# Gated cross-attention with mixture of experts: query squares as two fp16 halves, and other places for roots and layer norms

### What is the reference?

```python
def rmsnorm(x, g, eps=1e-5):
    return x * jax.lax.rsqrt(jnp.mean(jnp.square(x), -1, keepdims=True) + eps) * g

h = _layernorm(x)
q = rmsnorm((h @ Wq).reshape(B, Sq, H, D), gq)
k = rmsnorm((ctx @ Wk).reshape(B, Skv, H, D), gk)
v = (ctx @ Wv).reshape(B, Skv, H, D)
p = softmax(einsum('bqhd,bkhd->bhqk', q, k) / sqrt(D))
x = x + tanh(g_xattn) * einsum('bhqk,bkhd->bqhd', p, v).reshape(B, Sq, H * D) @ Wo
h = _layernorm(x)
x = x + tanh(g_ffn) * ffn(h)      # top-1 router over 8 experts, and a shared expert
```

### What does the change do?

Four things. (1) ScalarE squares the queries (scaled by 0.25) twice, as fp32 and as fp16; GpSimd subtracts the two for a low half; TensorE sums both halves with an fp16 column of ones, as two fp16 matmuls for one fp32 matmul, and step `U` stands behind `N1`, as the last of a head. (2) The query roots of a pair of heads are made one period ahead of the pair's first head, in odd heads, where it was two ahead, in even heads, and their means (`W`) stand behind `T0`. (3) The next batch's token statistics and norms stand between the adding of a head (`A`) and `T3`, one head earlier for statistics and roots. (4) In the last batch the finished tokens' statistics are taken batch by batch, their roots go to GpSimd (they were a chain of VectorE operations in head 11), and their norms are two in each of heads 6 to 13, where they were four in each of heads 12 to 15.

```diff
-    PE_STEPS = "S2 {0} Q S3 V D0 D1 S4 D2 D3 {1} D4 S5 D5 D6 D7 P S6 {2} D8 D9 S7 D10 U {3} D11 D12 N0 N1 {4}"
+    PE_STEPS = "S2 {0} Q S3 V D0 D1 S4 D2 D3 {1} D4 S5 D5 D6 D7 P S6 {2} D8 D9 S7 D10 {3} D11 D12 N0 N1 U {4}"
-    DVE_STEPS = "T0 O D T1 {0} M0 L E T2 {1} F A T3 {2} M1 W {3} {4}"
+    DVE_STEPS = "T0 W O D T1 {0} M0 L E T2 {1} F A Y T3 {2} M1 {3} {4}"
-    STATS_AT, ROOTS_AT, NORM_AT, LOAD_AT, STORE_AT = 8, 9, 10, 13, 14
+    STATS_AT, ROOTS_AT, NORM_AT, LOAD_AT, STORE_AT = 7, 8, 10, 13, 14
...
+            def query_squares(b, h):
+                n = b * H + h
+                pool.wait_ge(q_sq_s, n + 1)
+                pool.wait_ge(rq_ps, n + 2)
+                pool.wait_ge(q_sq_hi, n + 1)
+                pool.sem_inc(paced_pool, 1)
+                pool.tensor_tensor(q_sq16[:, 1, :], q_sq[:, :], q_sq16[:, 0, :], ALU.subtract).then_inc(q_sq_lo, 1)
+
+            def finished_roots():
+                pool.wait_ge(f_var, 1)
+                v, y, t = (lnr[:, i, 0:NT - QT] for i in range(3))
+                root(pool, Chain(pool, f_root_chain), v, y, t, y).then_inc(f_root, 1)
...
-                if h % 2 == 0 and there(b, h, 2):
-                    query_norms(*at(b, h, 2))
+                if h % 2 and there(b, h, 1):
+                    query_norms(*at(b, h, 1))
...
+                if is_batch(b, B - 1) and h == 5:
+                    finished_roots()
                 for part in range(2):
                     if prepares(b + 1) and h == KEY_NORMS_AT[part]:
-                        key_norms(b + 1, part)
+                        key_norms(b + 1, part, lambda: query_squares(*at(b, h, 4)))
...
+                if there(b, h, 4) and not (prepares(b + 1) and not is_batch(b, -1) and h in KEY_NORMS_AT):
+                    query_squares(*at(b, h, 4))
...
                 pe.wait_ge(qp_lo_s, n + 1)
-                pe.sem_inc(paced_pe, 1)
+                pe.wait_ge(q_sq_lo, n + 1)
                 for t in range(QT):
-                    m = pe.matmul(SUM_PS[:, 2 * t + u:2 * t + u + 1], q_sq[:, u, t * P:(t + 1) * P], one_col[:, 0:1],
-                                  start=True, stop=True)
+                    sums, tokens = SUM_PS[:, 2 * t + u:2 * t + u + 1], slice(t * P, (t + 1) * P)
+                    pe.matmul(sums, q_sq16[:, 0, tokens], one_col[:, 0:1], start=True, stop=False)
+                    m = pe.matmul(sums, q_sq16[:, 1, tokens], one_col[:, 0:1], start=False, stop=True)
                 m.then_inc(rq_ps, 1)
...
-                act.activation(q_sq[:, u, :], Q_BANK[:, 0:SQ], ACT.Square).then_inc(q_sq_s, 1)
+                act.activation(q_sq[:, :], Q_BANK[:, 0:SQ], ACT.Square, scale=Q_SCALE).then_inc(q_sq_s, 1)
+                act.activation(q_sq16[:, 0, :], Q_BANK[:, 0:SQ], ACT.Square, scale=Q_SCALE).then_inc(q_sq_hi, 1)
...
-            def last_batch(h):
-
-                per = -(-(NT - QT) // 7)
-                if 4 <= h < 11:
-                    ln_stat(range(per * (h - 4), min(per * (h - 3), NT - QT)))
-                elif h == 11:
-                    ln_aggregate(range(NT - QT))
-                    dve.wait_ge(ln_aggr, NT - QT)
-                    token_rsqrt(0, NT - QT)
-                elif 12 <= h < 16:
-                    for t in range(4 * (h - 12), min(4 * (h - 11), NT - QT)):
+            def finished_tokens(b, h):
+
+                done = range((b - 1) * QT, b * QT)
+                if h == (14 if b < B - 1 else 3):
+                    ln_stat(done)
+                if h == (15 if b < B - 1 else 4):
+                    ln_aggregate(done)
+                if b == B - 1 and h == 5:
+                    dve.wait_ge(ln_aggr, NT - QT)
+                    dve.tensor_scalar(lnr[:, 0, 0:NT - QT], mv[:, 0:NT - QT, 1], EPS, None, ALU.add).then_inc(f_var, 1)
+                if b == B - 1 and h == 6:
+                    dve.wait_ge(f_root, 1)
+                if b == B - 1 and 6 <= h < 14:
+                    for t in NORM_ORDER[2 * (h - 6):2 * (h - 5)]:
                         token_norm(t)
+
+            def between_scores(b, h):
+                if h == STATS_AT and prepares(b + 1):
+                    tokens_stats(b + 1)
+                if h == NORM_AT and prepares(b + 1):
+                    tokens_norm(b + 1)
+                if 1 <= b < B:
+                    finished_tokens(b, h)
...
-                    elif kind == "W" and h % 2 == 0 and there(b, h, 2):
-                        query_means(*at(b, h, 2))
+                    elif kind == "W" and h % 2 and there(b, h, 1):
+                        query_means(*at(b, h, 1))
+                    elif kind == "Y":
+                        between_scores(b, h)
...
-                if h == STATS_AT and prepares(b + 1):
-                    tokens_stats(b + 1)
-                if h == NORM_AT and prepares(b + 1):
-                    tokens_norm(b + 1)
...
-                if is_batch(b, B - 1):
-                    last_batch(h)
```

More of the change, by code:

```diff
@@ L122, in flamingo_layer @@
     P_SCALE = 1024.0
+    Q_SCALE = 0.25
     LN_P_SCALE = 6.931471805599453
@@ L182, in flamingo_layer @@
         xmv = sb("xmv", [P, 2, QT, 2], F32)
-        one_col = sb("one_col", [P, 2], F32)
+        one_col = sb("one_col", [P, 4], F16)
         gates = sb("gates", [P, 4], F32)
@@ L208, in flamingo_layer @@
         q_lo = sb("q_lo", [P, 2, SQ], F16, att)
-        q_sq = sb("q_sq", [P, 2, SQ], F32, att)
+        q_sq = sb("q_sq", [P, SQ], F32, att)
+        q_sq16 = sb("q_sq16", [P, 2, SQ], F16, att)
         xn = sb("xn", [P, QT, DM], F32, att)
@@ L314, in flamingo_layer @@
         pt_ld = [[sem(f"pt_landed{u}{t}") for t in range(QT)] for u in range(2)]
-        f_lg_early = sem("f_lg_early")
+        f_lg_early, f_var, f_root, f_root_chain = map(sem, ("f_lg_early", "f_variance", "f_root", "f_root_chain"))
         f_small, f_w0, f_w1, f_xn, f_tp, f_thi, f_tlo, f_rt, f_rtc, f_lg, f_lgc, f_sel, f_sel2 = map(sem, (
@@ L331, in flamingo_layer @@
         w_hi_s, gate_s, q_sq_s, ctx_lo_s = map(sem, ("w_hi_done", "gate_tanh", "q_squared", "ctx_lo_done"))
+        q_sq_hi, q_sq_lo = sem("q_squares_hi"), sem("q_squares_lo")
         rq_mean, rk_chain, rq_chain, xt_hi_s, wk_th = map(sem, (
@@ L365, in flamingo_layer, with root @@
         ROOT_STEPS = 10
-        def root(pool, chain, v, y, t, out):
+        def root(pool, chain, v, y, t, out, halfway=None):
             chain(pool.tensor_scalar(y.bitcast(I32), v.bitcast(I32), -0.5, float(RSQRT_MAGIC), ALU.mult, ALU.add))
@@ L375, in root @@
             chain(pool.tensor_tensor(t, t, v, ALU.mult))
+            if halfway is not None:
+                halfway()
             chain(pool.tensor_scalar(v, t, 0.375, -1.25, ALU.mult, ALU.add))
@@ L610, in _ @@
             n = 2
-            pool.memset(one_col[:, 0:1], 1.0).then_inc(c_done, 1)
-            pool.memset(one_col[:, 1:2], 1.0).then_inc(c_done, 1)
+            pool.memset(one_col[:, 0:2], 1.0).then_inc(c_done, 1)
+            pool.memset(one_col[:, 2:4], 1.0).then_inc(c_done, 1)
             for i in range(4):
@@ L678, in low_half, with key_norms @@
                 pool.tensor_tensor(pq_lo[0][:, 0:KV], SP[u][0][:, :], pq_hi[0][:, 0:KV], ALU.subtract).then_inc(s_lo0, 1)
-            def key_norms(b, part):
+            def key_norms(b, part, halfway=None):
                 chain = Chain(pool, rk_chain, (b * 2 + part) * (ROOT_STEPS + 1), carrier=paced_pool)
@@ L696, in key_norms @@
                 chain(pool.tensor_scalar(v, sums, 1.0 / D, EPS, ALU.mult, ALU.add))
-                root(pool, chain, v, y, t, y).then_inc(rk_ready, 1)
+                root(pool, chain, v, y, t, y, halfway).then_inc(rk_ready, 1)
             def token_roots(b):
@@ L759, in period @@
                         ctx_low(0, i, k)
+                if there(b, h, 4) and not (prepares(b + 1) and not is_batch(b, -1) and h in KEY_NORMS_AT):
+                    query_squares(*at(b, h, 4))
+                if is_batch(b, -1) and h == H - 3:
                     split_wq(1)
@@ L766, in _ @@
             key_norms(0, 0)
+            query_squares(0, 0)
             periods(period)
@@ L873, in token_t @@
                     router_t()
-                pe.wait_ge(f_xn, 2 * g + 2)
+                pe.wait_ge(f_xn, NT - QT if g < NT // 2 - 1 else NT)
                 pe.wait_ge(f_tlo, g + 3)
@@ L1179, in query_out @@
                 n, u = b * H + h, h % 2
-                act.wait_ge(rq_ps, n + 1)
+                act.wait_ge(q_sq_lo, n)
+                act.wait_ge(rq_ps, n + 2)
                 act.wait_ge(qp_ps, n + 1)
                 act.wait_ge(q_ps, n + 1)
-                act.activation(q_sq[:, u, :], Q_BANK[:, 0:SQ], ACT.Square).then_inc(q_sq_s, 1)
+                act.activation(q_sq[:, :], Q_BANK[:, 0:SQ], ACT.Square, scale=Q_SCALE).then_inc(q_sq_s, 1)
+                act.activation(q_sq16[:, 0, :], Q_BANK[:, 0:SQ], ACT.Square, scale=Q_SCALE).then_inc(q_sq_hi, 1)
                 act.activation(q_hi[:, u, :], Q_BANK[:, 0:SQ], ACT.Copy).then_inc(q_hi_s, 1)
@@ L1405, in _ @@
```

(3 more changed lines are left out.)

### What did one profiled run look like?

One profiled execution on the slowest core, in us unless ns is written; L12 is line 12 of the kernel. 1 busy time (PEld: TensorE's weight loads), 2 busy tenths in 40 slices (PEclk: granted clock), 3 DMA queues, 4 the chain that ended last, 5 costly groups with the idle time before them and its releaser, 6 DMA issues.

```text
span 1973.1 us, 41323 instructions
## 1 busy us (share of the span) xinstructions
PE 1865.4 (95%) x13346; PEld 1301.9 (66%) x13346; DVE 1478.9 (75%) x3275; ACT 1356.3 (69%) x1970; POOL 1013.9 (51%) x1544
## 2 busy tenths in 40 slices
PE   6899999999999999999999999999999999788998
PEld 3456676666766676766766676666666777565565
DVE  4677877888778877887888788887888778855334
ACT  4677777777777777777777777777777777543332
POOL 3256664566465754675466646664566544413003
PEclk8999999999999999999999999999999999899999
DMA  5389999999999999999999999989998999967113
GB/s 188 115 197 224 229 193 223 220 235 197 231 198 236 199 234 203 227 225 202 222 225 231 203 222 221 235 192 214 221 231 177 214 240 235 200 134 302 46 57 97
DMA packets 929376, 399.29 MB, mean 202 GB/s; under 512 B 874753, under 2 KB 902545, under 8 KB 928017
## 3 DMA queue, kind: packets, MB, share of 16 engines
q1 hardware_dynamic: 918992, 364.18, 87.5%
q0 software_dynamic: 10176, 32.51, 5.2%
HBM read 153.30 MB, written 25.20 MB: 90 GB/s over the span
## 4 chain that ended last, share of the span: by engine, by line
PE 80%; DVE 7%; issue 4%; POOL 4%; ACT 3%; SPq 1%; DMA 1%; DVEq 0%; POOLq 0%; ACTq 0%
PE bank L352 17%; PE bank L353 16%; PE bank L354 16%; PE score_banks L352 9%; PE score_banks L354 8%; PE score_banks L353 8%; POOL pq_lo L678 3%; DVE sp L1455 3%; PE bank L903 1%; ACT pq_hi L1204 1%; SPq L509 1%; DVE ht_lo L1640 1%; PE bank L845 1%; DMA rk_bcast<-keys_inverse_norms 1%; PE bank L1040 1%
## 5 line engine op out<-in xcount | busy, mean ns | idle before, releaser
L1455 DVE CUSTOM_DVE_ANT_0 sp<-score_banks,rk_bcast 128x802 f32<-128x802 f32 (+1 forms) x512 | 507.0, 990 | 252.0 <-PE score_banks L354 232.4
L678 POOL TENSOR_TENSOR pq_lo<-sp,pq_hi 128x1601 f16<-128x1601 f32 x128 | 414.2, 3236 | 528.1 <-ACT pq_hi L1204 528.1
L352 PE MATMUL bank<-pt_hi,ctx_hi 128*128 128x256 f16 (+1 forms) x1664 | 454.6, 273 | 7.1 <-issue 7.1
L354 PE MATMUL bank<-pt_hi,ctx_lo 128*128 128x256 f16 (+1 forms) x1664 | 454.2, 273 | 0.0
L353 PE MATMUL bank<-pt_lo,ctx_hi 128*128 128x256 f16 (+1 forms) x1664 | 454.1, 273 | 0.0
L1197 ACT ACTIVATE sp<-sp,nbias,rq 128x1601 f32<-128x1601 f32 x256 | 439.6, 1717 | 17.7 <-DVE nbias L1465 16.3
L1147 ACT ACTIVATE k_sq<-bank 128x512 f32<-128x512 f32 (+1 forms) x416 | 248.0, 597 | 271.1 <-PE bank L354 249.1
L1204 ACT ACTIVATE pq_hi<-sp 128x1601 f16<-128x1601 f32 x256 | 393.4, 1537 | 50.6 <-DMA pt_lo<-pq_lo 47.6
L352 PE MATMUL score_banks<-ctxt_hi,qp_hi 128*128 128x401 f16 (+1 forms) x1024 | 343.1, 335 | 29.8 <-DVE mx L1455 29.7
L353 PE MATMUL score_banks<-ctxt_lo,qp_hi 128*128 128x401 f16 (+1 forms) x1024 | 341.9, 334 | 0.0
L354 PE MATMUL score_banks<-ctxt_hi,qp_lo 128*128 128x401 f16 (+1 forms) x1024 | 341.8, 334 | 0.0
(11 more groups left out here) (274 smaller groups left out, 3166.1 us busy)
## 6 DMA issues: line engine op xcount, KB each, us to landing
rk_bcast<-keys_inverse_norms SPq DMA_DIRECT2D x128, 800.5 KB, 5.6
split_weights<-w POOLq DMA_DIRECT2D x54, 256.0 KB, 5.4
w<-split_weights SPq DMA_DIRECT2D x8, 1536.0 KB, 17.4
w_f<-_L_ffn_gate_up_proj_dram POOLq DMA_DIRECT2D x32, 256.0 KB, 5.7
ctx_f<-in_ctx_dram SPq DMA_DIRECT2D x8, 768.0 KB
pt_hi<-pq_hi SPq DMA_TRANSPOSE x256, 5.7
pt_lo<-pq_lo SPq DMA_TRANSPOSE x256, 5.2
w_f<-in_L_ffn_down_proj_dram POOLq DMA_DIRECT2D x16, 256.0 KB, 5.8
```

What stands on the lines that cost most here:

```text
L352: pe.matmul(ps, lhs[0], rhs[0], start=start, stop=False)
L354: return pe.matmul(ps, lhs[1], rhs[0], start=False, stop=stop)
L678: pool.tensor_tensor(pq_lo[0][:, 0:KV], SP[u][0][:, :], pq_hi[0][:, 0:KV], ALU.subtract).then_inc(s_lo0, 1)
L1455: dve.tensor_tensor_reduce(two(SP[u][q]), ps, two(RK[u]), 1.0, NEG, ALU.mult, ALU.max, mx2[:, q, j % 2:j % 2 + 1]).then_inc(s_scd, 1)
```

### What were the times without the change?

| | before |
|---|---|
| median of the runs, us | 1976.8 (1972.3 to 1992.17) |
| profiled execution, us (span) | 1974.82 (1973.1) |
| TensorE busy, us (share) | 1865.4 (95%) |
| VectorE | 1478.9 (75%) |
| ScalarE | 1356.3 (69%) |
| GpSimd | 1013.9 (51%) |
| chain that ended last, TensorE | 80% |
| TensorE waiting for VectorE's score maxima, us | 29.7 in 53 waits |

### Faster or slower?

The kernel now needs 5.4% more time.

The changed kernel takes 2084.36 us (median of 4 runs, 2081.26 to 2087.13) where the kernel before takes 1982.32 us in the same comparison: ratio 1.0539, 95% interval 1.0509 to 1.0569, so 102 us slower.

The account below looks back on a forecast made before the run. TensorE was taken to bound the attention, busy 95% of the span. Gains of 10, 7 and 8 us against losses of 3 and 2 gave 1976.8 - 25 + 5 = 1957 us, 8 in 10 between 1940 and 1980.

Parts of the forecast that it names:

- The step that failed: Late query roots on GpSimd: VectorE's bias stands still 1.5 to 2.6 us every second head, mostly absorbed; 3 us booked as loss.
- The way to a loss that the prediction named: Bias wait not absorbed: TensorE loses 0.6 us in each of 64 pairs, 38 us more, ending near 1995 us.
- The query sums: TensorE's sums of query squares, four fp16 passes for four fp32: 0.06 us saved over 128 heads, 8 us gained.
- The last batch: End of the last batch: root on GpSimd and two norms a head cut TensorE's waits for score maxima, 10 us back.
- the earlier ones: Each earlier batch loses 2.0 us waiting for score maxima; norms moved mid-list save half, seven times 1 us, so 7.
- late squares: Key roots on GpSimd push the query squares late once a batch, up to 1.5 us: 2 us loss in all.

### Why was the prediction wrong?

The forecast was a gain of 20 us, to 1957, with 8 in 10 between 1940 and 1980; measured were 1982.3 before and 2084.4 after, 102 us slower and outside that range.

**The main cause: the query root comes after VectorE wants it, and VectorE's list passes the delay to TensorE.** The bias of an exponential is made from a maximum of the scores and from the query root. In odd heads of the changed kernel the root, a chain of small operations on GpSimd, stands behind a 3.24 us subtraction and in one head ends at 814.66; VectorE has the maximum ready at 812.98 and its bias waits to 814.70. VectorE works in order, so its own subtraction `pq_lo` (low half of the probabilities) and the low half of the queries `q_lo` behind it are late too, and TensorE, which bounds the kernel, stops for `q_lo` before its query-by-keys matmuls: 91.6 us in 56 waits where it had been 2.4 us. Making the same root ahead of GpSimd's subtraction, with everything else as changed, brought the time from 2084.4 to 1999.1 us. Moving only the roots and their means, in the kernel before, took it from 1979.0 to 2121.2 us.

**The step that failed: "the maxima after it have slack of about 1 to 2 us before a score matmul waits, so most is absorbed; I book 3 us".** The prediction had seen the late root, and it put the bias wait at 1.5 to 2.6 us every second head; measured are 114.9 us in 56 waits, 2.05 us each. That this is inside has some luck in it. The root that it looked at ends at 765.06 (764.86 is the start of its last operation), 2.8 us after the bias began. But one operation of that chain took 1.75 us in place of 0.20 while VectorE's `pq_lo` ran, and `pq_lo` does not run while VectorE waits for the root: without that stretch it would have been 1.3 us. The prediction then followed the delay only to the score maxima. Between the bias and the next maximum stands `q_lo`, whose slack was 0.53 us (it ended at 764.54, TensorE used it at 765.07). So of each 2.05 us about 1.5 had to reach TensorE; the waits are 1.6 us each, and `pq_lo` takes longer in such a head besides (2.14 us, 1.82 in the kernel before). The way to a loss that the prediction named, a bias wait that isn't absorbed, was priced at 0.6 us a pair of heads, little over a third of what it was.

**A term that was left out: the means.** The roots are made from the means of the query squares. These were moved behind the first score bank, in the same head in which TensorE's query step, which overwrites their bank, waits for them early in its list. That is 34.2 us of new waits in 56 times. Putting back only the means gave 2058.7 us, 26 us less. With the root out of the way as well (two heads ahead) it was 1990.8 us: the gains overlap. That a head which is late for one reason has slack for the other would explain it, but this is argued and not shown.

**The stops also cost clock.** Windows of 4 us in the changed kernel, around a stop of 2.27 us for `q_lo` that ends at 847.67 (busy time of TensorE's matmuls and weight loads, VectorE, ScalarE and GpSimd, each with its instructions, then the granted clock):

```profile
844.00:848.00 4.00, 1.73 (x15) 1.21 (x14) 3.96 (x4) 2.03 (x3) 3.92 (x4) 1.00 1.04 242
848.00:852.00 4.00, 4.00 (x17) 2.10 (x16) 2.24 (x6) 2.30 (x3) 3.00 (x4) 0.57 0.85 183
852.00:856.00 4.00, 4.00 (x29) 2.35 (x27) 3.35 (x7) 2.66 (x4) 3.71 (x3) 1.00 0.38 97
```

After the stop the granted clock is at its lower level (1.2 of 2.4 GHz) for most of 4 us, and 17 matmuls run where 29 do in the next 4. The changed kernel has 24 stretches at the lower level (95.5 us together), the kernel before 9 (47.7 us). Of the 24, 16 begin at or shortly behind a stop for `q_lo`, of 1.95 to 2.52 us; not each stop of that size was followed by one (2.41 us, ending at 1665.0, was not). Over the whole span the clock was 0.978, against 0.984 with roots and means put back and 0.988 before; TensorE's busy time for the same number of matmuls was 1869.3, 1843.7 and, with the fp32 sums, 1865.4 us.

**The query sums were undervalued.** The sums of query squares were booked at 0.06 us saved a head; the four fp16 passes take 0.10 us where the fp32 ones took 0.36, so 0.26 us, or 33 us over 128 heads. The Trainium skill, "TensorE: Matmul & The Clock Gate", section "Weight-path perf modes — Fast Weight Load (FWL) and DoubleRow", says that a fast weight load is in use for 128 weights of a type other than fp32; the trace agrees with it in that a weight load of these sums takes 96 ns in fp16 and 192 ns in fp32. The fp16 passes start 25 ns apart, the fp32 ones took 90 ns each.

**The last batch gained about half of what was booked, once the root was out of the way.** For the norms of the finished tokens, moved and spread there, 10 us were booked. Fifteen heads of that batch take 176.2 us before (1594.0 to 1770.2), 168.2 us with roots and means put back, and 186.5 us as changed. Of the 8.0 us, the shorter query sums of ten heads make 2.6, which leaves about 5.4. TensorE's wait for the score maxima in these heads fell from 13.0 to 5.1 us, and the wait for transposes rose from 1.1 to 7.0. The head around VectorE's root chain took 14.4 us before (1680.59 to 1695.03); with roots and means put back the heads there take 9.5 to 11.8 us, all but the last (17.7, and 13.4 before). Two starts of the same step there:

```profile
1682.32 0.42 DVE L1508 SCALAR_TENSOR_TENSOR ot_lo<-bank,ot_hi 128x256 f16<-128x256 f32 x1
1692.99 0.42 DVE L1508 SCALAR_TENSOR_TENSOR ot_lo<-bank,ot_hi 128x256 f16<-128x256 f32 x1
```

Over the whole span the wait for the score maxima fell from 29.7 to 15.5 us, where 17 us were booked for the last batch and the earlier ones.

**Where the rest of the expected gain went.** Even with root and means back the kernel takes 1990.8 us, 12 us more than the kernel before on the same chip. The query sums are 33 us shorter and TensorE's busy time falls by 21.7 us (1865.4 to 1843.7), but it waits 24.0 us for the low half of the squares, which stands last in GpSimd's list, and 28.5 us where it was 7.1 for the transposes of the low probabilities, which the profile puts under "issue": 28 of 30 such waits end 0.20 to 0.23 us after such a transpose has landed. The prediction had booked 2 us for late squares and nothing for the transposes. What makes the transposes late isn't shown. ScalarE, which makes the high halves ahead of them, squares each query a second time, and the DMA queue that issues them waits 113.6 us for GpSimd's low half of the probabilities, where it was 51.0.

Moving token statistics and roots one head later as well, back to where they had been, cut the wait for the squares to 6.9 us, yet the time was 2001.7 us. The layer norms in the middle of VectorE's list then waited up to 1.3 us for their root, and beside GpSimd's subtraction two of them took 3.91 us instead of 0.73, which held TensorE for 3.6 to 3.8 us in five of the batches.

### What carries over to other kernels?

When an operation in an in-order list will be late, follow the delay through every operation that stands behind it up to the next idle time, and look up the slack of each one's reader; the tightest of them sets the loss, as `q_lo` did here, and not the first one that comes to mind. A producer that is moved later, to another engine, or behind a long operation needs its end set against the reader's start in the old trace, in the heads where that engine's list is longest. A reader that is moved into the middle of a list turns its own wait into a wait of all that follows. And an operation of VectorE that is moved can come to stand beside a long one of GpSimd, and then take several times as long.

### What did the runs show of the hardware?

- VectorE and GpSimd hold each other up. Two layer norms of 128x256 fp32 take 0.73 us with none of GpSimd's subtractions beside them (the first row, of the kernel with roots and means put back). They take 3.92 us when the subtraction runs from 702.44 to 705.66, and 3.91 us in another kernel; in the kernel before two took 1.98 us, the last 0.40 of it after that subtraction had ended. The other way round, in the kernel before, a GpSimd operation of 0.20 us took 1.75 us while VectorE's `pq_lo` ran (the other rows). In the changed kernel VectorE's `pq_lo` takes 2103 ns in the mean, 1876 before. The Trainium skill, "GPSIMD Engine Reference", section "Specifications", says that GpSimd's SBUF interfaces are shared with VectorE and that they contend when VectorE has two SBUF inputs or works in a 2-port mode; `pq_lo`, with its two SBUF inputs, agrees.

```profile
870.55 0.73 DVE L1387 TENSOR_SCALAR xn<-x_all,xmv,lnx 128x256 f32<-128x256 f32 x2
...
762.38 1.82 DVE L1476 TENSOR_TENSOR pq_lo<-sp,pq_hi 128x1601 f16<-128x1601 f32 x1
762.50 1.75 POOL L377 TENSOR_TENSOR rs<-rs 128x4 f32<-128x4 f32 x1 [0.18 <-POOL rs L376]
```

- Matmuls of one column with fp16 weights of 128x128 start 25 ns apart. The Trainium skill, "TensorE: Matmul & The Clock Gate", section "Back-to-back issue gap", names about 25 ns as the issue floor for 1 to 64 columns, with which the trace agrees.
- One stop of TensorE of 2.27 us was followed by matmuls at the lower clock level from 848.35 to 851.79, where one of 512 columns takes 0.63 us instead of 0.38.
- A matmul that waits for a DMA transpose starts about 0.20 us after it has landed (28 of 29 such waits of the kernel with roots and means put back, 0.20 to 0.23 us).
